# A mixture of experts after attention: eight y buffers for four, and row weights kept in the list of places

**Trace summary.** How to read it: one execution, slowest core, us unless ns; L and a number is a source line. 1 busy time by engine, 2 the same in 40 slices (tenths; PEclk the granted TensorE clock), 3 DMA queues, 4 the chain that set the end, 5 groups by cost and what they waited for, 6 DMA issues and landing times.

```text
span 1189.8 us, 27473 instructions
## 1 busy us (share of the span) xinstructions
PE 987.9 (83%) x6188; PEld 810.3 (68%) x6189; DVE 732.2 (62%) x1832; ACT 564.1 (47%) x1249; POOL 591.7 (50%) x569
## 2 busy tenths in 40 slices
PE   4789887897887731899999998898999999899980
PEld 4567555565664421789878787787878888788870
DVE  7777776777777253476656665565655665566650
ACT  4578666575764510244434453343434443444430
POOL 5121262543534465455655565465555555556661
PEclk9799898898988955899989999999999999999995
DMA  3210201201011031577777878678776878677776
GB/s 105 70 46 16 80 23 58 76 3 57 21 38 40 19 110 55 138 171 172 162 170 171 197 156 195 137 167 183 150 190 146 197 161 188 146 159 159 133 127 194
DMA packets 62844, 142.38 MB, mean 120 GB/s; under 512 B 12080, under 2 KB 14640, under 8 KB 62672
## 3 DMA queue, kind: packets, MB, share of 16 engines
q0 software_dynamic: 37184, 80.67, 34.6%
q1 hardware_dynamic: 25616, 61.19, 16.5%
HBM read 93.49 MB, written 52.00 MB: 122 GB/s over the span
## 4 chain that ended last, share of the span: by engine, by line
DMA 25%; PE 16%; issue 10%; POOL 5%; POOLq 3%; ACT 1%; DVE 0%; DVEq 0%; ACTq 0%
DMA acc<-x_in,add_idx 20%; DMA probs<-expert_rows,gather_idx 5%; PE s_exp L870 3%; PE s_max L845 3%; PE s_max L849 3%; POOL acc L572 2%; PE s_max L854 2%; PE t_ps L831 2%; POOLq L597 2%; PE s_exp L874 2%; POOL places L518 2%; POOL probs L569 1%; PE o_ps L837 1%; PE tq_ps L822 0%; DMA probs<-expert_rows,tile_tokens 0%
## 5 line engine op out<-in xcount | busy, mean ns | idle before, releaser
L572 POOL DMA_INDIRECT acc<-x_in,add_idx x144 | 233.4, 1621 | 103.6 <-DMA acc<-x_in,add_idx 49.0
L569 POOL DMA_INDIRECT probs<-expert_rows,gather_idx x146 | 158.6, 1086 | 194.6 <-issue 159.1
L1398 DVE TENSOR_TENSOR xT_lo<-t_ps,xT_hi 128x512 fp32r<-128x512 f32 x146 | 100.8, 691 | 154.0 <-ACT xT_hi L1008 151.6
L1125 DVE TENSOR_REDUCE maxima<-s_max 128x2 f32<-128x512 f32 x240 | 156.0, 685 | 44.5 <-PE s_max L660 33.8
L932 ACT ACTIVATE probs<-s_exp 128x512 f32<-128x512 f32 x256 | 144.2, 608 | 64.0 <-PE s_exp L677 62.7
L870 PE MATMUL s_exp<-kT,hT_hi 96*128 x576 | 173.8, 424 | 0.0
L518 POOL DMA_INDIRECT places<-token_of_row,place x128 | 125.4, 980 | 49.0 <-issue 38.2
L1012 ACT ACTIVATE silu_g<-s_max (+1 forms) x145 | 48.1, 331 | 200.9 <-PE s_max L854 200.9
L854 PE MATMUL s_max<-qT,xT_lo 128*128 (+1 forms) x580 | 138.7, 361 | 0.0
L845 PE MATMUL s_max<-qT,xT_hi 128*128 (+1 forms) x580 | 131.7, 350 | 1.7 <-ACT xT_hi L1008 1.0
L677 PE MATMUL s_exp<-qT,kT 128*128 128x512 f32 x256 | 112.7, 490 | 23.5 <-DMA qT<-maxT 16.2
(11 more groups left out here) (178 smaller groups left out, 1603.0 us busy)
## 6 DMA issues: line engine op xcount, KB each, us to landing
w_gu<-in_L_ffn_w_gate SPq DMA_DIRECT2D x32, 384.0 KB, 4.7
w_gu<-in_L_ffn_w_up SPq DMA_DIRECT2D x32, 384.0 KB, 6.1
w_dn<-in_L_ffn_w_down SPq DMA_DIRECT2D x32, 384.0 KB, 7.9
expert_rows<-rows_sb SPq DMA_DIRECT2D x8, 544.0 KB, 2.8
x_in<-in_x SPq DMA_DIRECT2D x8, 512.0 KB, 4.9
x_res<-in_x SPq DMA_DIRECT2D x8, 512.0 KB, 4.5
acc<-x SPq DMA_DIRECT2D x8, 512.0 KB, 3.2
out<-acc SPq DMA_DIRECT2D x8, 512.0 KB, 8.1
```

Of the source, the lines that this page charges most:

```text
L569: pool.indirect_dma_start(xg[slot], None, rows_d, bass.IndirectOffsetOnAxis(tokens.bitcast(U32), 0)).then_inc(x_got[slot], 16)
L572: pool.indirect_dma_start(acc_d, bass.IndirectOffsetOnAxis(tokens.bitcast(U32), 0), y[slot], None, compute_op=ALU.add).then_inc(y_sent[slo ...
L1125: dve.tensor_reduce(maxima[:, c, 4 * j + 2 * i:4 * j + 2 * i + 2], banks[u % len(banks)][:, :].rearrange("p (a s) -> p a s", a=2), AX.X, A ...
L1398: dve.tensor_tensor(xT_lo[:, :], xT_ps[:, :], xT_hi[:, :].bitcast(F32), ALU.subtract).then_inc(xt_ready, 1)
```

**Timings so far.**

| what | before |
|---|---|
| time, median of 3 (lowest to highest) | 1187.95 us (1184.19 to 1194.14) |
| the profiled execution, its own time | 1191.46 us |
| its span in the profile | 1189.8 us |
| busy PE / DVE / ACT / POOL | 987.9 / 732.2 / 564.1 / 591.7 us |
| 0 to 440 us: busy PE / DVE | 343.55 / 307.16 us |
| 500 to 560 us: busy PE, DMA share | 59.26 us, 0.82 |
| 560 to 1160 us: busy PE, granted clock, DMA share | 558.09 us, 0.97, 0.76 |
| acc add, issue to landing, 560 to 1160 us | median 5.2 us, 4.6 to 10.2 |
| gather, issue to landing, 560 to 1160 us | median 5.3 us, 3.3 to 8.2 |

**Computes.**

```python
def _layernorm(x, axis=-1, eps=1e-05):
    m = jnp.mean(x, axis=axis, keepdims=True)
    v = jnp.var(x, axis=axis, keepdims=True)
    return (x - m) / jnp.sqrt(v + eps)

def attention(q, k, v):          # q [8, 256, 512], k = v = ctx [8, 256, 128]
    qh = q.reshape(8, 256, 8, 4, 16).transpose(0, 2, 3, 1, 4)   # 32 query heads, 8 key heads
    kh = k.reshape(8, 256, 8, 16).transpose(0, 2, 1, 3)
    vh = v.reshape(8, 256, 8, 16).transpose(0, 2, 1, 3)
    weights = softmax(jnp.einsum('bkgsd,bktd->bkgst', qh, kh) / 4)
    out = jnp.einsum('bkgst,bktd->bkgsd', weights, vh)
    return out.transpose(0, 3, 1, 2, 4).reshape(8, 256, 512)

def ffn(hidden_states, router_w, w_gate, w_up, w_down):         # E = 32, K = 8, I = 192
    x = hidden_states.reshape(-1, 512)
    probs = softmax(x @ router_w.T)
    rw, sel = jax.lax.top_k(probs, 8)
    rw = rw / jnp.sum(rw, axis=-1, keepdims=True)
    acc = 0
    for e in range(32):
        w_e = jnp.sum(jnp.where(sel == e, rw, 0), axis=-1)
        h = silu(x @ w_gate[e]) * (x @ w_up[e])
        acc = acc + h @ w_down[e] * w_e[:, None]
    return acc.reshape(8, 256, 512)

x = x + tanh(g_xattn) * attention(_layernorm(x), ctx, ctx)
x = x + tanh(g_ffn) * ffn(_layernorm(x), router_w, w_gate, w_up, w_down)
```

**Patch.** The expert rows lose their 32 weight columns. VectorE picks each chosen weight out by comparing the keys of all experts with the eight chosen ones, and pairs it with the token's number; GpSimd scatters pairs of 8 bytes. The list is read back as pairs, both halves are turned and put in the order of the tiles, and a tile's weights are one column of tile_w. There are eight y buffers, in q_stage; the wait that frees one looks four adds back and stands behind the gather. GpSimd's loop is over eight tiles, TensorE's over four as before, the number of tiles rounded up to eight. The diff, cut to its core:

```diff
-        rows_d = nc.dram_tensor("expert_rows", [ROWS, XW], F32, kind="Internal").ap()
-
-
-        places_d = nc.dram_tensor("places", [P * COLS, 1], F32, kind="Internal").ap()
+        rows_d = nc.dram_tensor("expert_rows", [ROWS, D], F32, kind="Internal").ap()
+
+
+        places_d = nc.dram_tensor("places", [P * COLS, 2], F32, kind="Internal").ap()
...
-        token_of_row = two(sb, "token_of_row", [P, SC])
+
+        pair = two(sb, "pair", [P, SC * TOP_K, 2])
+        gated = sb("gated", [P, 4 * I])
+        same = gated[:, 0:SC * TOP_K * E].rearrange("p (c k e) -> p c k e", c=SC, k=TOP_K)
...
         x_ring = probs_both
-        xg = [x_ring[:, i * XW:(i + 1) * XW] for i in range(4)]
-        y_ring = x_in_both
-        y = [y_ring[:, i * D:(i + 1) * D] for i in range(4)]
-        w_tok = sb("w_tok", [P, 2])
-        silu_g = sb("silu_g", [P, 2 * I])
-        h_both = sb("h", [P, 2 * I])
+        xg = [x_ring[:, i * D:(i + 1) * D] for i in range(4)]
+        y_ring = q_stage[:, :, :].rearrange("p c w -> p (c w)").bitcast(F32)
+        y = [y_ring[:, i * D:(i + 1) * D] for i in range(Y_RING)]
+        silu_g, h_both = gated[:, 0:2 * I], gated[:, 2 * I:]
...
-                    c = at // TOP_K
                     pool.indirect_dma_start(places_d, bass.IndirectOffsetOnAxis(place[q][:, at:at + 1].bitcast(U32), 0),
-                                            token_of_row[q][:, c:c + 1], None).then_inc(token_sent, 16)
+                                            pair[q][:, at, :], None).then_inc(token_sent, 16)
...
-            pool.sem_inc(y_open, 2)
+            pool.sem_inc(y_open, Y_AHEAD)
             for i in range(X_AHEAD):
                 if i >= 4:
                     pool.wait_ge(xt_full, i - 3)
-                    pool.wait_ge(wtok_ready, i - 3)
+                    pool.wait_ge(gidx_ready, i - 3)
                     hold(pool, pool_hold)
                 gather(i % 4, tile_tokens[:, i:i + 1] if i < 4 else gather_idx[:, i % 4:i % 4 + 1])
             pool.wait_ge(lists_ready, 1)
-            quads = pool.value_load(lists[0:1, LIST_QUADS:LIST_QUADS + 1], min_val=1, max_val=MAX_TILES // 4)
-            with pool.Fori(0, quads) as m:
-
-                for p in range(4):
-                    pool.wait_ge(y_sent[(p + 2) % 4], m * 16 + (16 if p < 2 else 32))
+            last_oct = pool.value_load(lists[0:1, LIST_OCTS:LIST_OCTS + 1], min_val=1, max_val=MAX_TILES // 8 - 1)
+
+
+            def added(p, m):
+                return m * 16 + (32 if p >= 0 else 16)
+
+            def oct(m, gathers):
+                for p in range(8):
+                    if p < gathers:
+                        pool.wait_ge(xt_full, m * 8 + (p + X_AHEAD - 3))
+                        pool.wait_ge(gidx_ready, m * 8 + (p + X_AHEAD - 3))
+                        hold(pool, pool_hold)
+                        ahead = (p + X_AHEAD) % 4
+                        gather(ahead, gather_idx[:, ahead:ahead + 1])
+
+                    pool.wait_ge(y_sent[(p + Y_AHEAD) % 8], added(p + Y_AHEAD - 8, m))
                     pool.sem_inc(y_open, 1)
-                    pool.wait_ge(xt_full, m * 4 + (p + X_AHEAD - 3))
-                    pool.wait_ge(wtok_ready, m * 4 + (p + X_AHEAD - 3))
-                    hold(pool, pool_hold)
-                    ahead = (p + X_AHEAD) % 4
-                    gather(ahead, gather_idx[:, ahead:ahead + 1])
-
-                    opens = pool.value_load(lists[0:1, bass.ds(m * 4 + (LIST_FIRST + p), 1)], min_val=0, max_val=16)
-                    pool.wait_ge(y_free, m * 4 + (p + 3))
-
-                    pool.wait_ge(y_sent[(p + 3) % 4], m * 16 + opens + (0 if p == 0 else 16))
+                    opens = pool.value_load(lists[0:1, bass.ds(m * 8 + (LIST_FIRST + p), 1)], min_val=0, max_val=16)
+                    pool.wait_ge(y_free, m * 8 + (p + 3))
+
+                    pool.wait_ge(y_sent[(p - 1) % 8], m * 16 + opens + (0 if p == 0 else 16))
                     hold(pool, pool_hold)
                     add_rows(p, add_idx[:, p:p + 1])
-            for a in range(4):
-                pool.wait_ge(y_sent[a], quads * 16 + 16)
-                pool.wait_ge(x_got[a], quads * 16 + (32 if a < X_AHEAD - 4 else 16))
+
+            with pool.Fori(0, last_oct) as m:
+                oct(m, 8)
+            oct(last_oct, 4)
+            for a in range(Y_RING):
+                pool.wait_ge(y_sent[a], added(a, last_oct))
             pool.sem_inc(moe_done, 1)
...
-                m = pe.transpose(tk_ps[:, c * P:(c + 1) * P], token_of[:, c * P:(c + 1) * P], ident[:, :])
+                m = pe.transpose(tk_ps[:, c * P:(c + 1) * P], pair_of[:, c * P:(c + 1) * P, 0], ident[:, :])
+            m.then_inc(turned_ps, 1)
...
+                m = pe.transpose(s_max_both[:, c * P:(c + 1) * P], pair_of[:, c * P:(c + 1) * P, 1], ident[:, :])
             m.then_inc(turned_ps, 1)
...
+            pe.wait_ge(turned, 2)
+            for c in range(COL_PARTS):
+                m = pe.matmul(o_ps[:, 0:TILE_COLS], weights_T[:, c * P:(c + 1) * P],
+                              chosen[:, c * TILE_COLS:(c + 1) * TILE_COLS], start=(c == 0), stop=(c == COL_PARTS - 1))
+            m.then_inc(tiles_ps, 1)
...
+            act.wait_ge(turned_ps, 2)
+            act.copy(weights_T, s_max_both[:, 0:COLS]).then_inc(turned, 1)
...
-                dve.tensor_tensor(rows_sb[q][:, :, D:], weighted[:, :, :], broadcast(row2[:, 0, :], E),
-                                  ALU.mult).then_inc(w_rows, 1)
+                step(dve.tensor_tensor(weighted[:, :, :], weighted[:, :, :], broadcast(row2[:, 0, :], E), ALU.mult))
...
+                wide = [P, SC, TOP_K, E]
+                step(dve.tensor_tensor(same[:, :, :, :], key[:, :, :].unsqueeze(2).to_broadcast(wide),
+                                       top[:, :, :].unsqueeze(3).to_broadcast(wide), ALU.is_equal))
...
+                step(dve.tensor_tensor(same[:, :, :, :], same[:, :, :, :], weighted[:, :, :].unsqueeze(2).to_broadcast(wide),
+                                       ALU.mult))
...
-                step(dve.tensor_copy(token_of_row[q][:, :], token[:, :]))
+                step(dve.tensor_reduce(pair[q][:, :, 1].rearrange("p (c k) -> p c k", c=SC), same[:, :, :, :], AX.X, ALU.add))
+                step(dve.tensor_copy(pair[q][:, :, 0].rearrange("p (c k) -> p c k", c=SC),
+                                     token[:, :].unsqueeze(2).to_broadcast([P, SC, TOP_K])))
...
-                dve.tensor_copy(w_tok[:, bass.ds(p, 1)], x_ring[:, bass.ds((i & 3) * XW + (e + D), 1)])
-                dve.tensor_copy(gather_idx[:, bass.ds(i & 3, 1)], tile_tokens[:, bass.ds(i + 4, 1)]).then_inc(wtok_ready, 1)
+                dve.tensor_copy(gather_idx[:, bass.ds(i & 3, 1)], tile_tokens[:, bass.ds(i + 4, 1)]).then_inc(gidx_ready, 1)
...
-                                         scalar=w_tok[:, bass.ds(p, 1)],
+                                         scalar=tile_w[:, bass.ds(i, 1)],
...
+            dve.wait_ge(tiles_ps, 2)
+            dve.tensor_copy(tile_w[:, :], o_ps[:, 0:TILE_COLS]).then_inc(weights_ready, 1)
```

More of the change, by code:

```diff
@@ L32, in flamingo_block @@
     ROWS = T + 2 * P
-    XW = D + E
     PLACES = T // P
@@ L49, in flamingo_block @@
     X_AHEAD = 6
+    Y_RING, Y_AHEAD = 8, 4
     SLOT_BITS = SLOT.bit_length() - 1
@@ L78, in flamingo_block @@
         ones = sb("ones", [P, P], BF16)
-        zeros = sb("zeros", [P, XW])
+        zeros = sb("zeros", [P, D])
         first_place = sb("first_place", [P, E])
@@ L112, in flamingo_block @@
         x1 = two(sb, "x1", [P, SC, D])
-        rows_sb = two(sb, "rows_sb", [P, SC, XW])
+        rows_sb = two(sb, "rows_sb", [P, SC, D])
         xnT = sb("xnT", [P, SC, D])
@@ L141, in flamingo_block @@
         LIST_E, LIST_FIRST, LIST_START, LIST_QUADS = 256, 512, 768, 768 + E + 1
-        LIST_SLOTS, QUADS = LIST_QUADS + 1, 60
+        LIST_OCTS = LIST_QUADS + 1
+        LIST_SLOTS, QUADS = LIST_OCTS + 1, 60
         lists = sb("lists", [1, LIST_SLOTS + QUADS], I32)
@@ L146, in flamingo_block @@
         slot_bits = sb("slot_bits", [1, QUADS])
-        assert MAX_TILES // 4 <= QUADS and 4 * QUADS + 4 <= 2 * P
+        assert MAX_TILES % 8 == 0 and MAX_TILES // 4 <= QUADS and 4 * QUADS + 4 <= 2 * P
         assert MAX_TILES + 4 + X_AHEAD <= TILE_COLS <= LIST_E
-        token_of = sb("token_of", [P, COLS])
+        pair_of = sb("pair_of", [P, COLS, 2])
+        weights_T = xn[:, 0, :]
         tokens_T = xnT[:, :, :].rearrange("p c d -> p (c d)")[:, TILE_COLS:TILE_COLS + COLS]
@@ L153, in flamingo_block @@
         spare_no = sb("spare_no", [P, 1])
-        pad_token = sb("pad_token", [P, TILE_COLS])
+        pad_token = xnT[:, :, :].rearrange("p c d -> p (c d)")[:, TILE_COLS + COLS:2 * TILE_COLS + COLS]
         tile_tokens = sb("tile_tokens", [P, TILE_COLS], I32)
+        tile_w = xn[:, 1, 0:TILE_COLS]
         gather_idx = sb("gather_idx", [P, 4], I32)
-        add_idx = sb("add_idx", [P, 4], I32)
+        add_idx = sb("add_idx", [P, Y_RING], I32)
```

(63 more changed lines are left out.)

**After the run.** New time over old: 0.9527, so faster.

The kernel takes 1132.57 us (median of 4 runs, 1129.02 to 1134.4), before it took 1187.61 us (median of 4, 1184.19 to 1194.14): a ratio of 0.9527, 95% interval 0.9477 to 0.9576. The profiled execution took 1129.02 us and its span is 1127.3 us.

The account below looks back on a forecast made before the run. The prediction took the tile loop to be bound by TensorE at 4.18 us a tile, slowed by GpSimd's wait for the add two tiles earlier. Its sum was 1188 - 60 + 13 = 1141 us, range 1122 to 1163.

Parts of the forecast that it names:

- the undisturbed stretch before: Tile loop: where nothing holds TensorE up, one tile follows the next after 4.18 us, against 4.72 us from 560 to 1160 us.
- 5.2 us: Tile loop: time for the add two tiles earlier to land, for which GpSimd holds back the next gather with four y buffers.
- about 60 of the 69 us: Tile loop, 560 to 1160 us: 69 us lost against 4.18 us a tile, of which about 60 us should come back.
- The wait at each new expert: GpSimd's wait for the add just before stays, but about 1 us a tile in hand can make it up.
- a DMA share of 84% in place of 86%: Tile loop at 4.18 us a tile: DMA 86% busy, or 84% with rows 6% narrower.
- The strongest way to the other side: Two more adds in flight lengthen each landing, gathers come no sooner, the 69 us stay: 1201 us; slower was given 0.03.
- about 8 us: First part: cost of VectorE's three added passes, 2.1 us for each of eight batches, VectorE being only partly the limit.
- the last batch's 2 us: End of the first part: the last batch's added VectorE passes lie wholly on the path, 2 us.
- VectorE is only partly the limit in the first part: First part: reason for counting only about 8 us for passes of 2.1 us in each of eight batches.
- The 3 us for the list: After the first part: the list of twice the size, its second turning and the weights' copy add about 3 us.
- the 13 us: Whole kernel: sum of the added costs, about 8 us, 2 us and about 3 us, set against the gain of 60 us.

**Why the prediction was right, and which terms were mis-sized.**

The main cause of the outcome is that the wait which frees a y buffer looks four adds back in place of two. With the eight buffers and their loop put alone into the kernel before, it took 1123.7 us against 1193.9 us in the same rounds. With the whole change but the wait two adds back and ahead of the gather, as with four buffers, it took 1198.5 us against the same 1193.9 us.

- **The direction and the range held.** 1141 us was forecast, 1122 to 1163, and 1132.6 us measured. The mechanism was the one forecast: GpSimd held the next gather until the add two tiles earlier had landed, and TensorE then stood idle for late rows. From 560 to 1090 us the gathers waited 122.3 us for adds before and not at all after, and the transposes waited 38.5 us for gathered rows before and not at all after. The tiles came every 4.18 us over the whole loop, which was the pace read from the undisturbed stretch before.
- **The wait was priced by the wrong landing time.** The forecast names 5.2 us, the median from an add's issue to its landing. At that size the wait would have cost little: when GpSimd came to it, the add two tiles back had been under way for 4.7 us or more. The loss came from the slow landings. In the trace before, 25 gathers waited more than 1.5 us, 118.8 us in all; each started about 1.0 us after the landing of an add that had taken 6.5 to 10.2 us and had been under way for 4.8 to 5.9 us when the wait began. With the wait four adds back and behind the gather, the add had been under way for 11.7 us or more.
- **The forecast named two things, looking further back and issuing the gather ahead of the wait. The first carries the gain.** With the wait four adds back but ahead of the gather the kernel took 1131.3 us, as fast as with the whole change. With the gather first but the wait two adds back it took 1181.5 us; the order saves some 20 us there (1198.5 us with the wait first), and nothing once the wait looks four adds back.
- **The gain in the tile stage was mis-sized: "about 60 of the 69 us", measured 77.4 us** from the first turned rows to the last add, 689.9 to 612.5 us. The 69 us were those of 600 us of the loop, and a part was written off for stalls that would remain. None remained, TensorE being busy for 530.00 of 530 us. And the end of the loop was not looked at: from the last down product to the last add it took 12.7 us before and 3.8 us after. The wait is not all of that: with the new loop, which also leaves out the last four gathers, and the wait still two adds back, it took 6.1 us (wait first) and 8.3 us (gather first). The buffers and their loop alone brought 68.1 us of the 77.4 us.
- **The wait at each new expert, which stays, is made up, as forecast.** The adds still waited 47.2 us for earlier ones between 560 and 1090 us, and nothing waited for them.
- **The narrower rows counted for a DMA share of 84% in place of 86%; they bring nothing.** The share measured was 0.85, and with rows of 544 columns again 0.87 and the same time, 1132.9 us. The strongest way to the other side, adds in flight that make every landing longer, did not come: from 560 to 1090 us an add landed in 5.4 us (median) against 5.3 us before, and the longest took 7.5 us against 10.2 us. With the wait two adds back the longest took 9.6 and 10.6 us in the two changed kernels that had it so, and with the wait four adds back 7.0 to 7.5 us in all five. Why the slow landings go with the short lookback is not shown.
- **The cost in the first part was mis-sized: "about 8 us" and the last batch's 2 us, measured 18.0 us.** The step that failed was "VectorE is only partly the limit in the first part", which counted little more than half of the passes' time. All of it came out: the three passes took 17.8 us in eight batches, and without them the places were ready at 437.6 us, 17.4 us earlier and as before, and the kernel took 1113.2 us. VectorE was busy for only 307 of the first 440 us before, but TensorE waits for its maxima in the attention, and these waits grew from 23.0 to 33.9 us between 100 and 420 us.
- **The 3 us for the list were mis-sized too.** From the places to the first turned rows it took 39.8 us in place of 41.8 us. The list lands in 3.6 us in place of 2.8 us and has a second half to turn, but from the start of its read to the first turned rows it took 13.0 us in place of 13.2 us. The rest of the gain lies ahead of that: GpSimd issued its last scatter 24.4 us after the places were ready, in place of 26.2 us.

The errors partly cancelled: the tile stage gave 17 us more than forecast, the first part and the list took 3 us more than the 13 us. In the profiled executions the sum is +18.0 - 2.0 - 77.4 - 1.1 = -62.5 us, which is 1127.3 - 1189.8. The medians differ by 55.0 us: this profiled execution of the kernel after was its fastest run, 1129.02 us, and that of before, 1191.46 us, was above the median.

Matmul busy time hid how much was to be had. In the loop before, from 560 to 1160 us, TensorE was busy for 93% (558.09 of 600 us), as if only 7% were open, while at the undisturbed pace 69 of the 600 us, 11.5%, were. A part of the difference is the clock: for 30.7 us, right around idle times of 2.0 to 2.8 us, it was granted at half, and matmuls at half clock count as busy; half of these 30.7 us, about 15 us, is an estimate of what that cost. The Trainium skill, on the page "Perfetto Trace Analysis", section "Identifying the Most-Contended Engine", holds matmul busy time for no good measure of the way to the roof, as matmuls are pipelined, and names MFU (the share of the peak FLOP rate that is used) and the busy share of the weight loads instead. The traces agree as to the weight loads: their share rose from 492.25 / 600 = 82% to 482.37 / 530 = 91%, a factor of 1.11, beside 4.72 / 4.18 = 1.13 in the pace. The same page, section "Optimization Strategy", says that a gap which repeats on the engine that should be saturated can mean that there is no room for the next tile, as with too few buffers. The runs here agree: with four y buffers the wait could look back only two adds, and the gaps are gone with eight.

**What to carry to other kernels.**

- Where one engine issues both the loads and the read-modify-write stores of a loop, each wait for a store holds the loads behind it too. Size the ring so that the wait looks back further than the slowest landing, not the median: here adds landed in 5.2 us (median) but in up to 10.2 us, and the one two back had been under way for only 4.8 to 5.9 us where the long waits began. Four back was enough, and then the order of wait and load no longer mattered.
- Look for the undisturbed stretch in the trace before and take its pace as the goal of the whole loop, ends included; count the idle time by that pace, not by the busy share of TensorE.
- A change in two halves should be timed in halves: the buffers alone took 1123.7 us, 9 us less than both together. The pairs cost 18 us in the first part, and the tile stage of the whole change is 9 us shorter.

**What was not expected of the hardware.**

- VectorE was busy for 70% of the first 440 us, and yet 17.8 us of added passes made the first part 18.0 us longer, and taking them out gave back 19.3 us of the kernel's time (1132.6 to 1113.2 us).
- With DMA busy for 0.85 to 0.87 of the time, the loop of indirect gathers and adds still ran at TensorE's pace, with adds landing in 5.2 to 5.4 us (median) as at 0.76, and the slowest add landed sooner (7.5 us at most) than at 0.76 (10.2 us).
- Idle times of 2.0 to 2.8 us on TensorE went with 3.4 to 6.8 us at half of the clock, eight times in the loop before; in one of them four products of down took 2.06 us in place of 1.18 us. Two other idle times of 1.9 and 2.3 us left the clock at full speed.
- Scattering pairs of 8 bytes took GpSimd no longer than scattering 4 bytes: 966 ns in place of 967 ns each (median of 128).
